# Batch 0's Q rows stored ahead of the last norm rows, and score tiles interleaved with the transposes of x1

## The edit

ScalarE's store of batch 0's Q parts moves ahead of its copy of the fourth projection and of batch 3's norm rows. The norm rows move behind the copies of the transposes of batches 1 and 2. On TensorE the six transpose pieces of batches 1 to 3 no longer stand ahead of the score tiles: one follows each second tile, and they go to banks 6 and 7 instead of the score banks 0 and 1, once the last residual of the scan's output has been read from bank 7. The score tiles wait for the operands' load alone. GpSimd fills `vv` ahead of the row scale of batch 3.

```diff
--- before.py
+++ after.py
@@ -778,10 +778,13 @@
             def turn_x1(i):
                 b, c = i // DC, i % DC
                 pe.wait_ge(x1n_done, TT * (b + 1))
-                if i >= 2:
+                if i >= DC + 2:
                     pe.wait_ge(xt_out, i - 1)
+                elif i >= DC:
+                    pe.wait_ge(res_done, SEED + TT * B)
+                o = bank[i if i < DC else 6 + i % 2]
                 for t in range(TT):
-                    last = nc.tensor.transpose(bank[i % 2][:, t * P:(t + 1) * P], x1[:, b, t, c * P:(c + 1) * P], ident)
+                    last = nc.tensor.transpose(o[:, t * P:(t + 1) * P], x1[:, b, t, c * P:(c + 1) * P], ident)
                 last.then_inc(xt_mm, 1)
 
             def project(b, i, ks, o):
@@ -949,12 +952,13 @@
                 if t % 2 == 0:
                     pe.wait_ge(rest2_done, t // 2 + 1)
                 project_values(0, t, bank[2 + t // 2][:, :])
-            for i in range(2, B * DC):
-                turn_x1(i)
+            pe.wait_ge(xt_out, DC)
+            for m in range(STEP):
+                scores(m)
+                if m % 2 and DC + m // 2 < B * DC:
+                    turn_x1(DC + m // 2)
             pe.wait_ge(xt_out, B * DC)
             pe.wait_ge(rest2_done, SIDES * DC)
-            for m in range(STEP):
-                scores(m)
             for j in range(HG):
                 scores(STEP + 2 * j)
                 scores(STEP + 2 * j + 1)
@@ -1153,7 +1157,8 @@
                 act.wait_ge(xt_mm, i + 1)
                 if i >= DC:
                     act.wait_ge(op_mm, SEED + TT * B)
-                nc.scalar.activation(x1T[:, i % DC, i // DC * L:(i // DC + 1) * L], bank[i % 2][:, :], ACT.Copy).then_inc(xt_out, 1)
+                nc.scalar.activation(x1T[:, i % DC, i // DC * L:(i // DC + 1) * L], bank[i if i < DC else 6 + i % 2][:, :],
+                                     ACT.Copy).then_inc(xt_out, 1)
 
             def first_part(b, i, o):
                 side, c = 1 - i % 2, i // 2
@@ -1203,12 +1208,11 @@
 
             for i in range(2):
                 keep_x1(i)
-            for i in range(SIDES * DC):
+            for i in range(SIDES * DC - 1):
                 first_part(0, i, bank[2 + i][:, :])
-            for t in range(TT):
-                norm_row(B - 1, t)
             act.wait_ge(lo2_done, 2)
             store_side(act, 0, 1)
+            first_part(0, SIDES * DC - 1, bank[1 + SIDES * DC][:, :])
             stored(act, 0, 0)
             act.wait_ge(st_tail, (4 * B + SIDES * PRODUCTS) * 16)
             load_side(act, 0, 0)
@@ -1217,7 +1221,11 @@
             act.wait_ge(neg0, 2)
             for i in range(PAIRS):
                 keep_values(0, i, bank[2 + i][:, :])
-            for i in range(2, B * DC):
+            for i in range(2, (B - 1) * DC):
+                keep_x1(i)
+            for t in range(TT):
+                norm_row(B - 1, t)
+            for i in range((B - 1) * DC, B * DC):
                 keep_x1(i)
             for j in range(HG):
                 keep_maxima(0, j)
@@ -1360,11 +1368,11 @@
 
             for i in range(SIDES * DC):
                 third_part(0, i)
-            row_scale(B - 1)
             nc.gpsimd.memset(vv, 0.0).then_inc(neg0, 1)
             pool.wait_ge(neg0, 1)
             nc.gpsimd.memset(vv.rearrange("p s t (h d) -> p s t h d", d=HP)[:, :, :, :, HD:HD + 1].rearrange(
                 "p s t h o -> p (s t) (h o)"), 1.0).then_inc(neg0, 1)
+            row_scale(B - 1)
             for b in range(B):
                 if b + 1 < B:
                     mask_addends(b + 1)
```

## What the kernel has to compute

```python
x = _layernorm(x + _L0_attn_ref(x, ...), axis=-1)            # Mamba block
x = _layernorm(x + _L0_xattn_ref(x, ctx_1024, ctx_1024, W_q, W_k, W_v, W_o, itok_BxS_8_8191, itok_BxS2_1_8191, mask), axis=-1)
x = _layernorm(x + _L0_ffn_ref(x, ...), axis=-1)

def _L0_xattn_ref(query, keys, values, W_q, W_k, W_v, W_o, query_pos, key_pos, mask):
    scale = 1.0 / np.sqrt(HEAD_DIM)
    Q = (query @ W_q.T).reshape(b, q_len, NUM_HEADS, HEAD_DIM).transpose(0, 2, 1, 3)
    K = (keys @ W_k.T).reshape(b, k_len, NUM_HEADS, HEAD_DIM).transpose(0, 2, 1, 3)
    V = (values @ W_v.T).reshape(b, k_len, NUM_HEADS, HEAD_DIM).transpose(0, 2, 1, 3)
    scores = jnp.einsum('bhqd,bhkd->bhqk', Q, K) * scale
    dist = (query_pos[:, :, None] - key_pos[:, None, :]).astype(scores.dtype)
    scores = scores - _slopes(NUM_HEADS)[None, :, None, None] * dist[:, None, :, :]
    scores = jnp.where(mask[:, None, :, :] == 0, -jnp.inf, scores)
    m = jnp.max(scores, axis=-1, keepdims=True)
    e = jnp.exp(scores - m)
    attn = e / (1.0 + jnp.sum(e, axis=-1, keepdims=True))
    return jnp.einsum('bhqk,bhkd->bhqd', attn, V).transpose(0, 2, 1, 3).reshape(b, q_len, DIM) @ W_o.T
```

## The kernel as it stood

| what | value |
|---|---|
| time, median of 3 runs | 1438.81 us (1438.67 to 1445.4) |
| the profiled execution | 1440.19 us, its span 1438.4 us |
| mean granted TensorE clock of its core | 0.911 of full speed |
| busy: TensorE, VectorE, ScalarE, GpSimd | 1151.8 (80%), 904.5 (63%), 683.8 (48%), 594.8 us (41%) |
| chain that ended last, by engine | PE 52%, POOL 13%, issue 12%, DVE 9%, ACT 1%, DMA 1% |

### One profiled run, no edit

How to read it: one execution, slowest core, us unless ns; L and a number is a source line. 1 busy time by engine, 2 the same in 40 slices (tenths; PEclk the granted TensorE clock), 3 DMA queues, 4 the chain that set the end, 5 groups by cost and what they waited for, 6 DMA issues and landing times.

```text
span 1438.4 us, 18652 instructions
## 1 busy us (share of the span) xinstructions
PE 1151.8 (80%) x5674; PEld 644.5 (45%) x5675; DVE 904.5 (63%) x1414; ACT 683.8 (48%) x1190; POOL 594.8 (41%) x334
## 2 busy tenths in 40 slices
PE   5755278787778887877999999999940999999990
PEld 2211033243243343342343544444530999999980
DVE  4888799989989989936766667665040332223225
ACT  2555356546545646613566465575520334343422
POOL 1111699979987988922204022000027111111112
PEclk9887599999998999996999999999975999999995
DMA  5700211200300300036433243110492111111105
GB/s 174 194 1 1 79 58 36 82 15 1 117 0 15 117 0 15 0 111 199 141 95 122 74 125 115 52 45 1 182 337 96 40 37 37 37 37 37 37 22 179
DMA packets 65921, 110.05 MB, mean 77 GB/s; under 512 B 7970, under 2 KB 48866, under 8 KB 63554
## 3 DMA queue, kind: packets, MB, share of 16 engines
q1 hardware_dynamic: 60602, 98.01, 21.1%
q0 software_dynamic: 3408, 9.33, 1.8%
q10 hardware_dynamic: 1856, 2.03, 0.4%
HBM read 80.06 MB, written 31.58 MB: 78 GB/s over the span
## 4 chain that ended last, share of the span: by engine, by line
PE 52%; POOL 13%; issue 12%; DVE 9%; ACT 1%; DMA 1%; ACTq 0%; POOLq 0%; DVEq 0%; SPq 0%
PE bank L1018 10%; PE bank L1029 9%; POOL arena L1326 9%; PE bank L840 5%; PE bank L853 4%; PE bank L828 4%; PE bank L842 4%; PE bank L747 4%; DVE arena L1498 2%; POOL sorted_x L1401 2%; PE bank L795 2%; PE bank L811 2%; DVE arena L1540 2%; PE bank L867 1%; POOL arena L1319 1%
## 5 line engine op out<-in xcount | busy, mean ns | idle before, releaser
L1326 POOL TENSOR_TENSOR arena<-arena 128x1024 f32<-128x1024 f32 x128 | 297.3, 2354 | 2.5 <-POOL arena L1319 2.2
L1498 DVE TENSOR_TENSOR_SCAN arena<-bank,arena 128x1024 f32<-128x1024 f32 x128 | 290.3, 2277 | 9.0 <-ACT bank L1138 8.6
L1576 DVE CUSTOM_DVE_ANT_0 arena<-bank,arena 128x512 bf16<-128x512 f32 x256 | 174.5, 690 | 127.1 <-PE bank L828 124.5
L747 PE MATMUL bank<-arena,cst 128*128 128x512 f32 x512 | 251.7, 626 | 2.3 <-DVE arena L1522 1.9
L1138 ACT ACTIVATE bank<-arena 128x511 f32 (+1 forms) x256 | 166.0, 681 | 145.9 <-DVE arena L1498 145.6
L1185 ACT ACTIVATE arena<-bank 128x512 f32<-128x512 f32 x256 | 152.2, 598 | 141.0 <-PE bank L842 138.6
L1256 ACT ACTIVATE arena<-bank,arena 128x128 f32<-128x128 f32 x312 | 89.3, 370 | 179.2 <-PE bank L1018 179.2
L723 PE MATMUL bank<-arena,onehot 96*128 (+1 forms) x256 | 82.6, 406 | 110.2 <-DVE arena L1540 97.1
L1407 POOL DMA_INDIRECT results<-arena,place_of x39 | 53.7, 1378 | 238.6 <-DVE arena L1767 238.6
L747 PEld LDWEIGHTS bank<-arena,cst 128*128 128x128 f32 x512 | 101.6, 200 | 105.0 <-issue 85.8
L1018 PE MATMUL bank<-arena 128*128 128x128 f32 x1248 | 147.8, 277 | 0.2 <-DVE arena L1761 0.2
(11 more groups left out here) (181 smaller groups left out, 1519.8 us busy)
## 6 DMA issues: line engine op xcount, KB each, us to landing
arena<-b_rows SPq DMA_DIRECT2D x16, 1024.0 KB, 4.8
arena<-in_we SPq DMA_DIRECT2D x16, 1024.0 KB, 12.8
arena<-oper SPq DMA_DIRECT2D x31, 448.0 KB, 5.1
oper<-arena SPq DMA_DIRECT2D x84, 128.0 KB, 1.8
arena<-sorted_x SPq DMA_DIRECT2D x39, 128.5 KB
arena<-in_mask SPq DMA_DIRECT2D x4, 1024.0 KB, 6.4
arena<-in_maskT SPq DMA_DIRECT2D x4, 1024.0 KB, 5.4
arena<-results SPq DMA_DIRECT2D x8, 512.0 KB, 7.5
```

The costliest lines, as they stand in the source:

```text
L747: last = nc.tensor.matmul(ybank, ident, hs[:, u % RH, j, :], start=q == 0 and j == 0, stop=q == NQ - 1 and j == QN - 1)
L1326: nc.gpsimd.tensor_tensor(hs[:, u % RH], dx[:, c % 2:c % 2 + 1, :].broadcast_to([P, QN, L]), Ball[:, q * QN:(q + 1) * QN, :], ALU.mult).th ...
L1498: nc.vector.tensor_tensor_scan(h, banks[:, u % RA * QN * L:(u % RA + 1) * QN * L], h, 0.0, ALU.mult, ALU.add).then_inc(scan_done, 1)
L1576: nc.vector.tensor_tensor_reduce(junk[:, m % 2, :], bank[m % 2][:, :], mq[:, k // G % 2, t, :], -1.0, 3e38, ALU.add, ALU.min, negm[:, k % ...
```

## Expected

One chain of waits at the handover from scan to attention was taken to hold everything. 16 us earlier start less 4 us lost gives 12 us, so 1426.5 us, 8 times in 10 between 1420 and 1432.5.

## On the chip

The edit saved 1.0% of the run time.

The changed kernel takes 1425.78 us (median, 1422.91 to 1428.46), the kernel before 1438.74 us beside it: a ratio of 0.990, 95% interval 0.9883 to 0.9917. It is 13.0 us faster, with the prediction at 1426.5 us. (The medians alone give 0.991; one run of the kernel before took 1445.4 us.) The profiled execution took 1425.82 us, its span 1424.0 us, with a granted TensorE clock of 0.917 of full speed (0.911 before).

What follows compares the result with a forecast made beforehand.

Steps and rivals of the forecast that it cites:

- Start of the tiles: At the handover from scan to attention: score tiles begin near 639 instead of the first row maximum at 655.30, 16 us earlier.
- Transposes between tiles: On TensorE between score tiles: a transpose group takes 0.89 us, two row maxima 1.4 us; 0.35 us lost for each of six, 2 us.
- The seventh transpose: On TensorE: it waits until ScalarE has done four copies and four norm rows of about 0.5 us; a stall of 2 us.
- forecast sum of 12 us: Earlier start less the losses at the transposes: 16 - 4 = 12 us, with everything behind moving forward with it.
- GpSimd's fill: Risk on GpSimd: the early fill with zeros holds VectorE's row statistics; part of a slower case of about 1442 us.
- What lies behind: After the handover: everything behind moves forward with the 12 us, since its waits hang on the same signals.
- a worse order of the later DMAs: Risk in the attention: its later DMA order falls worse; part of a slower case of about 1442 us, slower given 0.03.
- the load, which might have met the mask traffic: Risk at the operands' load, forecast at 5.9 us: it meets the mask traffic; part of a slower case of about 1442 us.
- ScalarE's last copy of the projections, held up by the six issues: Risk in ScalarE's queue: the six store issues hold this copy; part of a slower case of about 1442 us.

## Looking back

### Why the prediction came out as it did

**The main cause.** Before, the six issues that store batch 0's Q rows stood in ScalarE's queue behind the last four norm rows, which wait for GpSimd's row scale. Two things stood behind that store: the load of the attention's operands, and, further down ScalarE's queue, the copies of x1's transposes, behind which the score tiles stood. The rows were ready at 626.5 us, and their first issue came at 640.25. Moving the store ahead of the norm rows brought the operands' load from 644.48 to 632.47 us, 1.0 us of it because the scan ended earlier in that execution. With the store, the norm rows and GpSimd's fill moved and TensorE's order left as it was, the kernel took 1429.45 us, 10.0 us under the 1439.43 us of before. With the transposes moved between the tiles on TensorE, and the store and the fill left as before, it took 1433.34 us, 6.1 us under it. In the traces, counted from the first transpose of x1 to the first matmul that brings the row maxima back, the two parts gave 8.2 and 4.6 us (48.2 us before, 40.0 and 43.6 with one part), and both together 12.8 us (35.4). So they add up in the traces; the times give 16.1 us for the two parts and 13.0 us for both together, which the intervals of the ratios (0.9918 to 0.9953, 0.9943 to 0.9971, and 0.9883 to 0.9917 with the whole change) leave room for. The store decides when the operands land and when ScalarE comes to the copies of the transposes. The order on TensorE decides whether tiles that have their operands stand behind those transposes: before, the tiles began 4.4 us after the load had landed (650.4 and 654.75), and with the store and the fill moved alone over 6 us after.

**Start of the tiles: forecast 16 us earlier, 15.1 measured.** It was right that the store is ready early, that the load then takes 6 us as before, and that VectorE is free by then. The missing 0.9 us lies in the landing of the store. With the 1.0 us of the earlier scan added, the issue of the store that landed last ended at 630.4, as forecast, but the store took 3.00 us to land instead of the forecast 1.85 us; why is not shown. The forecast order of the load, the copies and the maxima held.

**Transposes between tiles: forecast 2 us lost over six, none lost at the first four.** This step failed. It put 0.35 us lost for each, without a working, beside 0.89 us for a transpose (four matmuls) and 1.4 us for two row maxima. The 0.89 us came from a stretch in which the trace shows the granted clock at 0.63, the 1.4 us from one at half clock. In the changed kernel each of the first four transposes takes 0.60 us at a clock of 0.99, and the first ten row maxima run without a gap. TensorE's clock was treated as given, and the change moved it: tiles alone ran at 0.50 for most of the loop, 1.40 us for two maxima; tiles with transposes between them ran at full clock, 1.22 us for two. The changed kernel came to its tiles at full clock (1.00 from 632 to 639, under the projections) and kept it. With the transposes between the tiles but the store as before, TensorE had waited 12.45 us, started the tiles at 0.62, and was at 1.00 four us later; with the store and the fill moved and the transposes ahead of the tiles, the tiles ran at 0.50. So the transposes among the tiles make the difference. The Trainium skill (TensorE: Matmul & The Clock Gate, section "What's actually happening") has the array at 1.2 or 2.4 GHz by how busy it has been of late. The traces agree on the two levels: 0.50 with the tiles alone, 0.99 to 1.00 with transposes among them. The profile's busy time stands the other way round (5.98 of 7 us at 0.50, 4.57 of 7 us at 0.99): at half clock a tile counts as busy for 0.62 us instead of 0.39.

**The seventh transpose: forecast a stall of 2 us, 2.7 measured.** It was right that the norm rows stand in its way. TensorE waited 1.86 us for the norm rows, VectorE idled 2.66 us, and the clock fell to 0.50 for the tiles behind. With the last two transposes moved behind tiles 14 and 16, the way from the first maximum to the maxima's rows fell from 14.2 to 10.8 us. So this wait cost 3.4 us with what came of it. Beside it the faster tiles gave time back: without the wait the same way takes 1.05 us less than before (10.82 against 11.87), with it 2.4 us more (14.23), where 4 us more had been put. The forecast sum of 12 us stands against 12.8 in the trace and 13.0 in the times. Its errors went against each other, and that it came so near is luck in part: 0.9 us too much for the start, 3.05 us too much loss for the transposes (2 lost forecast, 1.05 gained), 1.4 us too little for the wait.

**GpSimd's fill.** It was only named as a risk, since the early fill might hold up VectorE's row statistics. It did not: they take 1.40 us beside the fill, as before without it. Its early place in fact carries part of the gain: with the fill behind the row scale again the kernel took 1429.16 us, 3.4 us more than with the whole change by the medians and 1.9 us by the trace up to the maxima's rows, because the copies of the values then wait for the fill (they start 5.35 us later, counted from the first transpose of x1), and everything ScalarE does for the transposes and norm rows stands behind them.

**What lies behind.** That everything behind the first 16 tiles moves forward as a block was right: from the first matmul that brings the maxima back to the end it is 771.2 us before and 770.6 us after, between 769.2 and 771.9 in the four kernels with parts of the change put back or moved. That scatter of 2.7 us is the limit of what the total times can tell here; why it differs from run to run stays open. Three more risks had been named, and none cost anything on the path: a worse order of the later DMAs would show in this stretch, the load, which might have met the mask traffic, took 6.02 us against 5.9 us before, and ScalarE's last copy of the projections, held up by the six issues, came only 0.6 us later, counted from the first transpose of x1.

### What to carry to other kernels

A DMA issue in a compute engine's queue waits for all that stands ahead of it there (13.8 us here, from 626.5 to 640.25); look when its data was ready, and move it ahead of work that waits for something else. Look also at what stands behind it in the same queue, since that waits as well. Fill TensorE's waits between small matmuls with other work that is ready, but put work that must still wait at the end, since what stands behind it in the queue waits too (a wait of 1.86 us cost 3.4 us here). When the clock is at half in the stretch that gives a duration, ask whether the change moves the clock before using that duration.

### What the runs showed of the hardware

Score tiles that TensorE makes one by one at VectorE's pace, without other work, ran at half clock: 0.50 in 660 to 667 us of the kernel before, where TensorE counts as busy for 5.98 of 7 us, and 0.50 again with the store and the fill moved and TensorE's order left as it was. The busy share alone does not tell the clock: with one piece of x1 (four small matmuls) transposed behind each second tile, PE is busy for 4.57 of 7 us and the clock is 0.99. With the same order on TensorE and the store left as before, the clock rose from 0.62 (649 to 653) to 1.00 (653 to 660) while tiles and transposes took turns. It did not rise behind the wait of 1.86 us in the changed kernel, where two more transposes and six tiles ran at 0.50. At full clock a tile's matmul of 512 columns takes 0.39 us instead of 0.62 us, so adding work to TensorE made the loop shorter, 1.22 instead of 1.40 us for two tiles.
